# A graph layer with layer norm on one core: the low part of one relu block between the transposes of the last group, and another order of group 1's VectorE and GpSimd work

## What was changed

In the last step the low part of relu block 0 of group LAST-1 goes between the large transpose and the four small ones, and the reduction `row_max` goes from behind the transposes to behind the moments of LAST-1, ahead of the low parts of the last group. In step 1 VectorE does the three low parts of group 0 ahead of the row products of group 2, and GpSimd's `wo_lo` no longer waits for those row products.

```diff
@@ turn(g), VectorE
                 dve.transpose(at_sb[:], weights[:].rearrange("p q n -> p (q n)")).then_inc(turned, 1)
+                if static(g, LAST):
+                    low_hidden(g - 1, 0)
                 dve.wait_ge(turned, g + 1)
@@ body(g, par), VectorE
                 turn(g)
-                if static(g, LAST):
-                    dve.wait_ge(adjmax, GROUPS)
-                    dve.tensor_reduce(row_max[:], adj_max[:], AX_XY, ALU.max).then_inc(rowmax_ready, 1)
+                if static(g, 1):
+                    for f in range(C):
+                        low_hidden(g - 1, f)
                 if before(g, LAST):
                     row_products(g + 1, 1 - par)
...
-                if not static(g, 0):
-                    for f in range(C):
+                if not (static(g, 0) or static(g, 1)):
+                    for f in range(1 if static(g, LAST) else 0, C):
                         low_hidden(g - 1, f)
...
                 moments(g - 1, (0, 1))
+                dve.wait_ge(adjmax, GROUPS)
+                dve.tensor_reduce(row_max[:], adj_max[:], AX_XY, ALU.max).then_inc(rowmax_ready, 1)
                 for f in range(C):
                     low_hidden(g, f)
@@ body(g, par), GpSimd
                 if static(g, 1):
-                    pool.wait_ge(xu_ready, g + 2)
                     pool.wait_ge(wo_hi_ready, 1)
                     pool.tensor_tensor(wo_lo[:], wo_sb[:], f32(wo_hi[:]), ALU.subtract).then_inc(wo_lo_ready, 1)
```

## The program it belongs to

```python
adj = dep_type_matrix != 0
dep_emb = dep_emb_table[dep_type_matrix]
hi_t = einsum('bid,de->bie', h, W1_w[:HID])[:, :, None, :] + einsum('bijd,de->bije', dep_emb, W1_w[HID:]) + W1_b
hj_t = einsum('bjd,de->bje', h, W2_w[:HID])[:, None, :, :] + einsum('bijd,de->bije', dep_emb, W2_w[HID:]) + W2_b
relevance = sum(hi_t * hj_t, axis=-1)
A = softmax(where(adj, relevance, -1e9), axis=2)
aggregated = einsum('bij,bjd->bid', A, h)
h_syn = relu(aggregated @ gcn_w + gcn_b)
out = layernorm(x + h_syn @ Wo_w + Wo_b)
```

## The kernel as it stood

| What | Value |
|---|---|
| Time, median of 3 runs (lowest to highest) | 376.71 us (376.21 to 377.17) |
| The profiled execution's own time, its span | 376.19 us, 374.3 us |
| TensorE (PE) busy, granted clock | 364.7 us (97% of the span), 0.998 |
| VectorE (DVE), ScalarE (ACT), GpSimd (POOL) busy | 73%, 48%, 39% |
| The chain that ended last: share of PE | 89% |
| GpSimd L1173 `wo_lo`: start, duration | 43.15 us, 2.69 us |
| GpSimd L1128 `bias_x`, L1116 `split_x`: mean | 3.52 us, 3.54 us |
| VectorE L930 `low_hidden`, three of group 0: start, duration together | 42.83 us, 2.06 us |
| VectorE L833 `row_products(2)`, four: start, duration together | 40.91 us, 2.00 us |
| VectorE weights of group 1 ready (L972) | 39.11 us |
| TensorE: `out(0, 0)` begins, the mix behind `out(0, 3)` begins | 45.89 us, 52.40 us |

### Profiler output for the unedited kernel

One profiled execution on the slowest core, in us unless ns is written; L12 is line 12 of the kernel. 1 busy time (PEld: TensorE's weight loads), 2 busy tenths in 40 slices (PEclk: granted clock), 3 DMA queues, 4 the chain that ended last, 5 costly groups with the idle time before them and its releaser, 6 DMA issues.

```text
span 374.3 us, 9938 instructions
## 1 busy us (share of the span) xinstructions
PE 364.7 (97%) x3827; PEld 316.7 (85%) x3827; DVE 274.8 (73%) x773; ACT 180.1 (48%) x371; POOL 144.9 (39%) x108
## 2 busy tenths in 40 slices
PE   8999999999999999999999999999999999999994
PEld 5787798988889898888989888898988989897893
DVE  1559768687786868788686878868677785867856
ACT  1566717165272715527272552727255282616552
POOL 1603461716134171613517152351715235142714
PEclk9999999999999999999999999999999999999999
DMA  7995005564443556344354534435553443550033
GB/s 236 353 328 170 28 10 176 168 185 132 146 158 92 174 168 182 120 156 158 88 179 168 182 113 154 165 89 179 168 179 101 162 161 100 168 170 4 17 112 129
DMA packets 43268, 55.48 MB, mean 148 GB/s; under 512 B 10352, under 2 KB 37488, under 8 KB 43248
## 3 DMA queue, kind: packets, MB, share of 16 engines
q1 hardware_dynamic: 42448, 54.30, 45.8%
q10 hardware_dynamic: 800, 0.90, 0.7%
HBM read 42.61 MB, written 12.58 MB: 147 GB/s over the span
## 4 chain that ended last, share of the span: by engine, by line
PE 89%; DVE 7%; DMA 1%; POOL 1%; ACT 1%; issue 1%; POOLq 0%
PE banks L463 25%; PE banks L465 24%; PE banks L464 24%; PE banks L517 6%; PE banks L483 6%; PE banks L557 2%; DVE onehot L833 1%; DVE z_lo L923 1%; DMA w1t_sb<-in_w_t_dram 1%; DVE adj_max L916 1%; DVE at_sb L941 1%; POOL wo_lo L1173 1%; ACT prob L752 1%; DVE rel L953 1%; DVE at_sb L936 0%
## 5 line engine op out<-in xcount | busy, mean ns | idle before, releaser
L1128 POOL TENSOR_TENSOR y_sb<-y_sb,wob_sb 128x1536 f32<-128x1536 f32 x15 | 52.8, 3519 | 84.7 <-DVE y_sb L864 73.8
L764 ACT CAST z_hi<-banks 128x512 fp32r<-128x512 f32 x48 | 26.6, 588 | 99.3 <-PE banks L517 93.9
L842 DVE TENSOR_TENSOR y_sb<-banks,y_sb 128x384 f32<-128x384 f32 x60 | 33.4, 556 | 48.7 <-PE banks L465 44.3
L463 PE MATMUL banks<-wo_hi,hs_hi 128*128 128x384 f32 x180 | 60.7, 337 | 1.6 <-DVE xt_lo L930 1.2
L464 PE MATMUL banks<-wo_lo,hs_hi 128*128 128x384 f32 x180 | 60.5, 336 | 0.0
L465 PE MATMUL banks<-wo_hi,hs_lo 128*128 128x384 f32 x180 | 60.5, 336 | 0.0
L463 PE MATMUL banks<-z_hi,gcn_hi 128*128 128x512 f32 x144 | 58.3, 405 | 0.0
L463 PE MATMUL banks<-xt_hi,m_hi 128*128 128x512 f32 x144 | 57.2, 397 | 0.0
L465 PE MATMUL banks<-xt_hi,m_lo 128*128 128x512 f32 x144 | 56.4, 392 | 0.0
L465 PE MATMUL banks<-z_hi,gcn_lo 128*128 128x512 f32 x144 | 56.4, 392 | 0.0
L464 PE MATMUL banks<-z_lo,gcn_hi 128*128 128x512 f32 x144 | 56.1, 389 | 0.0
(11 more groups left out here) (103 smaller groups left out, 612.6 us busy)
## 6 DMA issues: line engine op xcount, KB each, us to landing
x_sb<-in_x_dram SPq DMA_DIRECT2D x16, 768.0 KB, 4.6
xt_sb<-in_x_t_dram SPq DMA_DIRECT2D x15, 768.0 KB, 6.5
y_sb<-in_x_dram SPq DMA_DIRECT2D x15, 768.0 KB, 4.5
out_dram<-y_sb SPq DMA_DIRECT2D x30, 384.0 KB, 2.5
adj_sb<-in_adj_dram SPq DMA_DIRECT2D x32, 64.0 KB, 3.1
xt_sb<-in_x_t_dram SPq DMA_DIRECT2D x2, 384.0 KB, 6.6
xt_sb<-in_x_dram SPq DMA_DIRECT2D x1, 768.0 KB, 6.1
w2t_sb<-in_w_t_dram SPq DMA_DIRECT2D x3, 192.0 KB, 4.5
```

Of the source, the lines that this page charges most:

```text
L463: pe.matmul(acc, a_hi, b_hi, start=first, stop=False)
L764: act.copy(by_graph(z_hi[:, f, :]), mixed(f)).then_inc(zhi, 1)
L842: dve.tensor_tensor(y_home(g, slot)[:, q, :], out_bank(g, q)[:, 0:HID], y_home(g, slot)[:, q, :], ALU.add).then_inc(added, 1)
L1128: pool.tensor_tensor(y_home(g, slot), y_home(g, slot), wob_sb[:].rearrange("p (o n) -> p o n", o=1).to_broadcast([P, PAIRS, HID]), ALU.add ...
```

## Expected

The prediction took TensorE, busy for 97% of the span, to bound the kernel at both places. Its terms, -1.2 - 0.5 + 1.8 = +0.1 us, gave 376.8 us, range 374.9 to 377.4.

## Measured

Change in run time: -0.21%.

The change makes the kernel faster by 0.2%: 375.96 us (median, 375.14 to 376.68) against 376.61 us (376.06 to 377.27) for the kernel before beside it, ratio 0.9979 with a 95% interval of 0.9972 to 0.9985. The profiled span went from 374.3 to 373.5 us.

The account below looks back on a forecast made before the run.

Parts of the forecast that it names:

- sum: Both places together: -1.2 - 0.5 + 1.8 = +0.1 us, that is 376.8 us.
- wait for the low part, last step: Last step: TensorE's wait for the first low part goes, as that would end near 345.0; gain 1.2 us.
- wait for the split of the output weights, step 1: Step 1: TensorE's wait for wo_lo goes, since wo_lo can begin at 39.2 and end at 41.9; gain 0.5 us.
- new wait for the first addition, step 1: Step 1: the first addition ends near 51.9, so out(0, 3), reached at 50.1, waits some 1.8 us.
- bias_x, product 1, mask, product 2, split_x, products 3 and 4: Step 1: VectorE and GpSimd take turns in this order, from bias_x's end at 45.4 to about 51.3.
- VectorE would do all four products before split_x got in: Step 1: products finish near 48, no wait at out(0, 3); gains 1.7 us, 375.0 us; over 0.3% faster: 0.34.
- the mask would get in ahead of product 1: Step 1: the last product slips to about 52, time about 377.3 us; no separate chance given.

## Review

### Why the prediction was wrong

The prediction said no change: 376.8 us, 0.1 us slower than before. The kernel got 0.2% faster, 375.96 against 376.61 us (ratio 0.9979, 0.9972 to 0.9985). The measured time lies within its range, 374.9 to 377.4, but the sign of its sum was wrong. The places of TensorE's waits, old and new, were named rightly. What failed were the sizes of all three terms: both gains were taken too small and the cost too large, so the errors added up.

**The cause of the outcome.** In the last step TensorE no longer waits for the low part of the first relu block; from one mix to the next it takes 11.09 instead of 12.53 us, and with this part alone the kernel took 375.31 against 376.61 us. In step 1 the change costs part of it back: from the first hidden matmul to the mix of group 1 it takes 20.23 instead of 19.55 us, and with this part alone the kernel took 377.28 against 376.61 us. The two parts alone add up to -0.63 us by these medians, the whole change gave -0.65. The sum of the two stretches is -0.76 us. The span changed by -0.8 us, and the stretch between the two places was 283.40 us in both.

| Term | predicted | measured | from |
|---|---|---|---|
| wait for the low part, last step | -1.2 us | -1.44 us | stretch between the last two mixes |
| wait for the split of the output weights, step 1 | -0.5 us | -0.74 us | the same stretch of step 1 with the new wait kept away, 18.81 against 19.55 us |
| new wait for the first addition, step 1 | +1.8 us | +1.42 us | 20.23 against 18.81 us |
| sum | +0.1 us | -0.76 us | |

**The two removed waits were taken 0.24 us too short each**, 0.48 of the 0.86 us by which the sum missed. The prediction took the idle time in the profile's table of waits, 1.2 and 0.5 us. That counts from the recorded end of the matmul before, which the profile models. But in a stream the next matmul starts before that end (steps of 0.17 to 0.23 us for matmuls of 0.34 to 0.39 us), and the matmul behind a wait is also 0.28 us ahead of its follower instead of 0.17 to 0.20. With only the reduction moved, the wait was 0.86 instead of 1.19 us and the stretch shorter by 0.33 us, so between these two lengths the extra did not change. The Trainium skill, TensorE: Matmul & The Clock Gate, Step-by-step: what each phase is for, says that the drain of one matmul overlaps the fill of the next. The steps in this trace agree, 0.17 us for matmuls of 0.34.

**The new wait was taken too long, though its cause was right.** The prediction said that VectorE's row products (two operands in SBUF) and GpSimd's instructions would hold each other up, and in which order: bias_x, product 1, mask, product 2, split_x, products 3 and 4. The trace shows that order. But it laid them end to end, about 0.5 us for each product, 0.4 for the mask and 3.5 for split_x, from 45.4 on, which put the end of product 4 at 51.3 us. (With the 0.55 and 0.41 us that it quotes, it would have been 51.5.) Consecutive instructions overlap in the record: counted from end to end, product 1 took 0.41 us, the mask 0.27, product 2 0.41, split_x 3.37 and products 3 and 4 together 0.90, and bias_x had ended at 45.30. So product 4 ended at 50.66, the first addition began at 50.59 instead of 51.3, and TensorE stood idle for 1.14 us and not 1.8. Counted from matmul to matmul, as the others are, the wait cost 1.4 us: the idle time was forecast 0.66 us too long, and some 0.26 us of lost overlap was again left out.

**The two engines exclude each other, and one turn costs.** With the same order on VectorE and bias_x waiting for the row products, each product took 0.55 us and the kernel 374.01 us, against 376.61 before. With only split_x kept behind the products it took 374.09 against 376.59 us, although product 1 was still held (2.88 us recorded). So bias_x's hold is free by itself, and split_x's hold of product 3 (3.86 us) is what TensorE feels; bias_x matters in that it keeps the products back until split_x meets them. The Trainium skill, SBUF — State Buffer, Who interferes with whom, says that a VectorE instruction with two SBUF inputs and a GpSimd instruction that reads SBUF exclude each other, the second waiting for the whole of the first. The trace agrees: 2.87 and 3.86 us for products that take 0.55 us alone, while the three low parts, with one operand in PSUM, took 2.07 us beside wo_lo and bias_x and 2.06 us where GpSimd stood idle. The runs show who excludes whom, and not through what.

**The prediction's rivals.** One was that VectorE would do all four products before split_x got in, for 375.0 us. That it did not do: product 3 waited for split_x. Where split_x was made to wait, the trace shows that case, and the kernel took 374.09 us. The gain is 2.50 us by the medians and 2.18 us in the two stretches, against the rival's 1.7; the ratio's interval (0.9919 to 0.9957) alone, 1.6 to 3.1 us, does not exclude 1.7. The other was that the mask would get in ahead of product 1. It did not either: product 1 ended at 45.71 and the mask at 45.98. Its price was set too high: by the prediction's own lengths product 4 would end near 51.5 in that order, not near 52.

Moving the low parts was needed too. With only GpSimd's wait left out, in the old order of VectorE, where the row products stand ahead of the low parts, the same turns fell on all four products, TensorE waited 7.2 us for the low parts, and the kernel took 385.92 us.

### What to carry to other kernels

When a wait of TensorE in a dense stream goes, count from the start of the last matmul ahead of it to the start of the second behind it, against the same steps without a wait; the idle time in the table of waits was short by nearly the same amount each time (0.23 to 0.28 us for idle times of 0.46 to 1.19 us), which matters once several terms under 2 us are summed. When an instruction's wait on GpSimd is taken away, look at all that follows in its queue: here the split of the weights itself was harmless, but its early start pulled forward bias_x and split_x, and split_x came between two VectorE instructions with two SBUF operands. A wait in the right place (ahead of split_x) gave 374.09 us where the change alone gave 375.96.

### What the hardware showed that was not expected

Where VectorE had an instruction with two SBUF operands ready and GpSimd one that reads SBUF, they took turns in every case here, also where VectorE's instructions stood directly behind each other: product, GpSimd, product, GpSimd. Four products of 0.55 us that met four GpSimd instructions took from 41.99 to 51.54 us, 9.6 us instead of 2.0. The kernel before has such a hold too: VectorE's `adj_max` (L916, two SBUF operands) took 3.29 us at 35.28 in step 1, beside a split_x that ended at 38.28, and 0.42 us in the last step. It is there in the kernel after as well.

The wait of 7.2 us that this made on TensorE cost more than its length. TensorE started again at 53.67; the granted clock was then 0.50 (the 1.2 GHz level) until about 58, with a step of 0.32 instead of 0.17 us a matmul, 1.8 us in all. Behind the waits of 1.14 and 1.19 us the steps were 0.17 to 0.18 us from the second matmul on, so the clock had not fallen. The Trainium skill, TensorE: Matmul & The Clock Gate, What's actually happening, gives half rate as the state of an idle TensorE; the trace agrees for the wait of 7.2 us, with its granted clock of 0.50 behind it.
